# K and V projections by pairs of heads in the two row halves of TensorE, with attention in one block

**Trace summary.** One profiled execution on the slowest core, in us unless ns is written; L12 is line 12 of the kernel. 1 busy time (PEld: TensorE's weight loads), 2 busy tenths in 40 slices (PEclk: granted clock), 3 DMA queues, 4 the chain that ended last, 5 costly groups with the idle time before them and its releaser, 6 DMA issues. The chain is left out here.

```text
span 1102.3 us, 19028 instructions
## 1 busy us (share of the span) xinstructions
PE 998.3 (91%) x6952; PEld 889.6 (81%) x6952; DVE 696.8 (63%) x1529; ACT 487.4 (44%) x1048; POOL 518.6 (47%) x568
## 2 busy tenths in 40 slices
PE   7899999649999999999999799999999998629984
PEld 5688999527899999999999689999999998318773
DVE  3388888775576766856754487777877876461111
ACT  3465666233343333433322455656655654413330
POOL 1177778693011002001000077676776776636875
PEclk9899999969999999999999899999999999859997
DMA  9000000040202202102020000000000000945883
GB/s 284 9 1 2 1 1 1 2 139 15 78 6 73 77 1 77 43 33 77 1 77 1 8 1 1 1 1 2 1 1 1 1 1 1 306 152 149 210 207 46
DMA packets 49442, 57.63 MB, mean 52 GB/s; under 512 B 5000, under 2 KB 45520, under 8 KB 49360
## 3 DMA queue, kind: packets, MB, share of 16 engines
q1 hardware_dynamic: 43216, 48.15, 13.7%
q0 software_dynamic: 6144, 8.39, 4.3%
HBM read 43.95 MB, written 12.58 MB: 51 GB/s over the span
## 5 line engine op out<-in xcount | busy, mean ns | idle before, releaser
L1058 ACT ACTIVATE f0.hid<-banks,f0.b 128x512 f32<-128x512 f32 x128 | 88.3, 690 | 229.0 <-PE banks L935 224.9
L952 PE MATMUL banks<-f0.w_hi,f0.h_hi 128*128 128x256 f32 x512 | 145.8, 285 | 0.0
L952 PE MATMUL banks<-f0.w_hi,f0.h_lo 128*128 128x256 f32 x512 | 142.5, 278 | 0.0
L952 PE MATMUL banks<-f0.w_lo,f0.h_hi 128*128 128x256 f32 x512 | 142.2, 278 | 0.0
L92 POOL TENSOR_TENSOR wait_carry<-one 128x1 f32<-128x1 f32 x35 | 7.8, 223 | 270.6 <-DVE f0.xn L1124 148.3
L705 POOL TENSOR_TENSOR a1.pT_lo<-a1.pT,a1.pT_hi 128x640 fp32r<-128x640 f32 x64 | 100.4, 1569 | 72.5 <-ACT a1.pT L566 72.5
L1143 DVE CAST f0.h_hi<-f0.hid 128x512 fp32r<-128x512 f32 x128 | 55.8, 436 | 122.3 <-ACT f0.hid L1058 122.0
L935 PE MATMUL banks<-f0.xT_hi,f0.w_hi 128*128 128x512 f32 x256 | 101.1, 395 | 8.5 <-DVE f0.w_lo L1137 8.5
L935 PE MATMUL banks<-f0.xT_hi,f0.w_lo 128*128 128x512 f32 x256 | 101.7, 397 | 0.0
L935 PE MATMUL banks<-f0.xT_lo,f0.w_hi 128*128 128x512 f32 x256 | 101.4, 396 | 0.0
L952 PEld LDWEIGHTS banks<-f0.w_hi,f0.h_hi 128*128 128x128 f32 x512 | 96.3, 188 | 5.3 <-issue 1.1
(11 more groups left out here) (240 smaller groups left out, 2869.6 us busy)
## 6 DMA issues: line engine op xcount, KB each, us to landing
stage<-f_w SPq DMA_DIRECT2D x16, 1024.0 KB, 6.3
f1.w<-f_w SPq DMA_DIRECT2D x48, 256.0 KB, 4.1
x_res<-x_in SPq DMA_DIRECT2D x4, 1024.0 KB, 11.2
xn_rows<-f1.xn SPq DMA_DIRECT2D x4, 1024.0 KB, 9.7
out<-x_res SPq DMA_DIRECT2D x4, 1024.0 KB, 10.5
stage<-a_wqT SPq DMA_DIRECT2D x1, 1024.0 KB, 5.7
stage<-a_wo SPq DMA_DIRECT2D x1, 1024.0 KB, 8.2
a0.w_next<-a_wk SPq DMA_DIRECT2D x1, 768.0 KB, 8.2
```

What stands on the lines that cost most here:

```text
L952: mm = pe.matmul(y_of(i, t), ht[:, i % RING, bass.ts(t, P)], w2_of(wt, j, f), start=(f == 0 and n == 0 and t % 2 == 0), stop=(f == FT - 1 ...
L1058: act.activation(hid[:, i % 2, :], h_bank[i % 2][:], ACT.Gelu, bias=b1[:, j, f:f + 1]).then_inc(gelu_done, 1)
```

**Old kernel.**

| what | value |
|---|---|
| time, median of 3 runs | 1110.58 us (1106.4 to 1112.1) |
| the profiled execution | 1104.49 us, span 1102.3 us, mean granted clock 0.957 |
| busy in the span: TensorE, VectorE, ScalarE, GpSimd | 998.3, 696.8, 487.4, 518.6 us |
| first scores of a0 | 44.30 us |
| TensorE busy and granted clock, 0 to 40 us | 32.97 us, 1.00 |
| 40 to 50 us | 6.63 of 10 us, 0.66 |
| 50 to 60 us | 7.60 of 10 us, 0.83 |

**Computes.**

```python
def _L0_xattn_ref(x, context, Wq, Wk, Wv, Wo, bo):     # L1 the same with HEADS = 16
    HEADS = 8; DIM_HEAD = 64
    q = (x @ Wq).reshape(B, Nq, HEADS, DIM_HEAD)
    k = (context @ Wk).reshape(B, context.shape[1], HEADS, DIM_HEAD)
    v = (context @ Wv).reshape(B, context.shape[1], HEADS, DIM_HEAD)
    attn = jax.nn.softmax(jnp.einsum('bihd,bjhd->bhij', q, k) * SCALE, axis=-1)
    out = jnp.einsum('bhij,bjhd->bihd', attn, v).reshape(B, Nq, HEADS * DIM_HEAD)
    return out @ Wo + bo
...
x = x + _L0_xattn_ref(_layernorm(x), ctx_768, ...)     # phase a0
x = x + _L0_ffn_ref(_layernorm(x), ...)                # phase f0: 2 of 8 experts for each batch
x = x + _L1_xattn_ref(_layernorm(x), ctx_768, ...)     # phase a1
x = x + _L1_ffn_ref(_layernorm(x), ...)                # phase f1: 16 experts choose 64 tokens each
```

**Modification.** Two jobs of projection become one: the 192 context dimensions are three chunks of 64 instead of two of 96, the context stands twice (partitions 0 to 63 and 64 to 127), the weights of even pairs of heads lie in the lower half of the rows, those of odd pairs in the upper half, and the halves write two banks. K is projected as soon as its weights are there, V's are waited for apart. Queries' and output weights are loaded ahead of batch 0. The two blocks of an attention phase are one, in both layers; between a0's remaining projections stand the first setup products and the first two preps, on other PSUM banks. Statistics of batch 1 stand between the first evictions, those of batches 2 and 3 one tile a step in steps 0 to 7 and 8 to 15.

```diff
-            wk, wv = ex[0:CH, 0:2, 0:heads * DH], ex[0:CH, 2:4, 0:heads * DH]
-            w_next = sb("w_next", [CH, 2, 2, HEADS[1] * DH])
-            cT = sb("ctxT", [CH, 2, B * NC])
+            own_w = [ex[:, 2 * n:2 * n + 2, :].rearrange("p a j -> p (a j)")[:, 0:KC * pairs // 2 * P]
+                     .rearrange("p (c n) -> p c n", c=KC) for n in range(2)]
+            w_next = sb("w_next", [P, 2, KC, HEADS[1] // 4 * P])
+            cT = sb("ctxT", [P, KC, B * NC])
...
-        FIRST = [(("setup", 0, 0), (4, 5)), (("setup", 0, 1), (6, 7)), (("setup", 0, 2), (0,)), (("setup", 0, 3), (1,)),
-                 (("setup", 0, 4), (4,)), (("prep", 0), (3,)), (("prep", 1), (2,))]
+        FIRST = [(("setup", 0, 0), (4, 5)), (("setup", 0, 1), (0, 1)), (("setup", 0, 2), (4,)), (("setup", 0, 3), (5,)),
+                 (("setup", 0, 4), (0,)), (("prep", 0), (1,)), (("prep", 1), (4,))]
...
+        OWN = pairs if load else 0
+        NEXT = HEADS[1] // 2 if load else 0
+        OWN_BANKS, NEXT_BANKS = [(0, 1), (2, 3), (4, 5)], [(6, 7), (2, 3)]
+
+        def next_of_first(j):
+
+            return [m for m in range(NEXT) if m * len(FIRST) // NEXT == j]
+
+        def proj_banks(n, m):
+            return NEXT_BANKS[m % 2] if n else OWN_BANKS[m % 3]
...
-        with nc.Block() as block:
-            @block.sync
...
-                    for dst, src, done in ((cT[:], halves(ctxT_in), proj_in), (wk, halves(wk_in[0]), proj_in),
-                                           (wv, halves(wv_in[0]), proj_in), (w_next[:, 0], halves(wk_in[1]), next_in[0]),
-                                           batch(0),
-                                           (wqT, wqT_in.rearrange("(c p) n -> p c n", p=P), pr.weights_in[0]),
-                                           (wo, wo_in.rearrange("(c p) n -> p c n", p=P), pr.weights_in[0]),
-                                           (pr.ident[:], ident, ident_in), batch(1),
-                                           (w_next[:, 1], halves(wv_in[1]), next_in[1]), batch(2), batch(3)):
...
         block = ctx.enter_context(nc.Block())
+
+        @block.sync
...
+                for dst, src, done in ((cT[:], ctxT_in, own_in[0]), (own_w[0], wk_in[0], own_in[0]),
+                                       (own_w[1], wv_in[0], own_in[1]), (w_next[:, 0], wk_in[1], next_in[0]),
+                                       (wqT, wqT_in.rearrange("(c p) n -> p c n", p=P), pr.weights_in[0]),
+                                       (wo, wo_in.rearrange("(c p) n -> p c n", p=P), pr.weights_in[0]),
+                                       batch(0), (pr.ident[:], ident, ident_in), (w_next[:, 1], wv_in[1], next_in[1]),
+                                       batch(1), batch(2), batch(3)):
...
         @block.tensor
         def _(pe):
+            def project(n, m):
+
+                half, pp = divmod(m, HEADS[n] // 4)
+                w = w_next[:, half] if n else own_w[half]
+                if pp == 0:
+                    if n:
+                        pe.wait_ge(next_in[half], 16)
+                    else:
+                        pe.wait_ge(own_in[half], 16 if half else 32)
+                if n and m:
+                    reach(pe, proj_copied, 2 * (OWN + m - 1))
+                elif not n:
+                    reach(pe, proj_copied, 2 * (m - 2))
+                for c in range(KC):
+                    for odd in range(2):
+                        rows = slice(DH * odd, DH * odd + DH)
+                        mm = pe.matmul(pr.bank[proj_banks(n, m)[odd]][:, 0:B * NC], w[rows, c, bass.ts(pp, P)], cT[rows, c, :],
+                                       start=(c == 0), stop=(c == KC - 1))
+                mm.then_inc(proj_done, 1)
...
-            for use in first_preps():
-                misc(*use)
+            for m in range(OWN):
+                project(0, m)
+            for m in next_of_first(0):
+                project(1, m)
+            if load:
+                pe.wait_ge(proj_copied, 2 * OWN)
+            pe.wait_ge(pr.weights_in[layer], 32)
+            for n, use, banks, before in FIRST_USES:
+                if n:
+                    for m in next_of_first(n):
+                        project(1, m)
+                if load and use == ("prep", 0):
+                    pe.wait_ge(ident_in, 16)
+                misc(n, use, banks, before)
...
@@ (ScalarE)
+            for use in FIRST_USES:
+                for m in next_of_first(use[0]):
+                    project_copy(1, m)
+                if use[1] == ("setup", 0, SETUP - 1):
+                    for u in range(AHEAD):
+                        normalise(act, u)
                 misc(*use)
...
@@ (VectorE)
+            for use in FIRST_USES:
                 misc(*use)
+                if load and use[0] in (2, 3):
+                    for t in range(NT // 2):
+                        take_stats(dve, 1, (use[0] - 2) * NT // 2 + t)
+                if load and use[0] == 4:
+                    for t in range(NT):
+                        take_aggr(dve, 1, t)
             for s in range(STEPS):
+                if load and s == 0:
+                    take_mean(dve, 1)
...
                 for b in range(LATE, B):
-                    if s < NT:
-                        take_stats(dve, b, s)
-                    if s == NT + b - LATE:
+                    t = s - STATS_FROM * (b - LATE)
+                    if 0 <= t < NT:
+                        take_stats(dve, b, t)
+                    if 1 <= t <= NT:
+                        take_aggr(dve, b, t - 1)
+                    if t == NT + 1:
                         take_mean(dve, b)
```

More of the change, by code:

```diff
@@ L26 @@
 NC, DC = 77, 192
-CH = DC // 2
 DH = 64
+KC = DC // DH
 GH = 8
@@ L187, in attention_phase @@
         if load:
-            wk, wv = ex[0:CH, 0:2, 0:heads * DH], ex[0:CH, 2:4, 0:heads * DH]
-            w_next = sb("w_next", [CH, 2, 2, HEADS[1] * DH])
-            cT = sb("ctxT", [CH, 2, B * NC])
-            proj_in, next_in = sem("proj_in"), [sem("next_wk_in"), sem("next_wv_in")]
+            own_w = [ex[:, 2 * n:2 * n + 2, :].rearrange("p a j -> p (a j)")[:, 0:KC * pairs // 2 * P]
+                     .rearrange("p (c n) -> p c n", c=KC) for n in range(2)]
+            w_next = sb("w_next", [P, 2, KC, HEADS[1] // 4 * P])
+            cT = sb("ctxT", [P, KC, B * NC])
+            own_in, next_in = [sem("wk_in"), sem("wv_in")], [sem("next_wk_in"), sem("next_wv_in")]
             ident_in = sem("ident_in")
@@ L209, in attention_phase @@
         BARE, LATE = (0, 2) if load else (B - 1, B - 1)
+        STATS_FROM = NT
         bare_stats = sb("bare_stats", [P, B, NT, 6])
@@ L260, in used_before @@
             return uses[s - 1][1] if s else len(FIRST_USES)
-        def first_preps():
-            return [use for use in FIRST_USES if use[1][0] == "prep"]
         def by_parity(banks):
@@ L331, in take_stats, with take_aggr @@
             dve.bn_stats(bare_stats[:, b, t, :], pr.x[:, b * NT + t, :]).then_inc(bare_stats_done, 1)
+        def take_aggr(dve, b, t):
+            dve.wait_ge(bare_stats_done, (b - BARE) * NT + t + 1)
+            dve.bn_aggr(bare_mv[:, b, t, :], bare_stats[:, b, t, :]).then_inc(bare_mv_done, 1)
         def take_mean(dve, b):
-            dve.wait_ge(bare_stats_done, ((b + 1 if b < LATE else B) - BARE) * NT)
-            for t in range(NT):
-                dve.bn_aggr(bare_mv[:, b, t, :], bare_stats[:, b, t, :]).then_inc(bare_mv_done, 1)
             dve.wait_ge(bare_mv_done, (b + 1 - BARE) * NT)
@@ L356, in normalise @@
                            bias=pr.shift[:, i:i + 1]).then_inc(xn_ready, 1)
-        with nc.Block() as block:
-            @block.sync
[L360 to L368, removed]
-                    for dst, src, done in ((cT[:], halves(ctxT_in), proj_in), (wk, halves(wk_in[0]), proj_in),
-                                           (wv, halves(wv_in[0]), proj_in), (w_next[:, 0], halves(wk_in[1]), next_in[0]),
-                                           batch(0),
-                                           (wqT, wqT_in.rearrange("(c p) n -> p c n", p=P), pr.weights_in[0]),
-                                           (wo, wo_in.rearrange("(c p) n -> p c n", p=P), pr.weights_in[0]),
-                                           (pr.ident[:], ident, ident_in), batch(1),
-                                           (w_next[:, 1], halves(wv_in[1]), next_in[1]), batch(2), batch(3)):
[L377 to L466, removed]
-                if load:
-                    pool.memset(pr.one[:], 1.0)
-                    for b in range(BARE, LATE):
-                        take_rstd(pool, b)
@@ L472, in attention_phase, with _, batch @@
-        block = ctx.enter_context(nc.Block())
+        block = ctx.enter_context(nc.Block())
+        @block.sync
+        def _(sp):
+            if load:
+                x_in, ident, ctxT_in, wk_in, wv_in, wqT_in, wo_in = load
+                def batch(b):
```

(81 more changed lines are left out.)

**Forecast.** TensorE's instruction stream was taken to bound the kernel where the change acts. Terms of -6.9, -3.1, -0.5, -1, -1 and -0.5 sum to -13.0 us: 1110.6 to 1097.6 us, range 1090 to 1104.

**Effect.** Faster: a run takes 1.5% less time than it did.

The kernel now takes 1093.07 us (median of 4 runs, 1091.79 to 1096.44) against 1111.34 us (4 runs, 1106.4 to 1112.12): a ratio of 0.9845, 95% interval 0.9821 to 0.9869, or 18.3 us less. The profiled execution took 1091.79 us, span 1090.0 us.

The account below looks back on a forecast made before the run.

Parts of the forecast that it names:

- The main cause: Opening's K and V projections: 64-row products run side by side on both row halves, three quarters of the time, about -6.9 us.
- the two largest terms: In the opening: projections in row halves, about -6.9 us, and handover to first scores cut to one eviction chain, -3.1 us.
- the statistics: Late batches' statistics left TensorE 3.01 us busy of 5; spreading them returns about 1 us of the 2 idle.
- the start: Kernel's opening: waiting for wk instead of wv starts TensorE perhaps 0.5 us earlier.
- The rival, no overlap: Projections: halves do not overlap, six products a pair instead of four, +13.8 us, ending near 1118 us; chance of slower 0.05.
- The handover: Between blocks before the first scores: waiting and transposes shrink to one eviction chain, estimated at 1.7 us: -3.1 us.
- the clock: First scores ran at clock 0.50 for 3.30 us; without the long gap most of half returns: -1 us.
- The second attention phase: Its opening has the same handover but now waits for reused banks: -0.5 us.

**Why the prediction was right.**

The prediction was 1097.6 us (range 1090 to 1104, 13.0 us less than before); the kernel takes 1093.07, 18.3 us less. The main cause is the one foreseen: products of 64 rows run side by side in the two halves of TensorE's rows; with products of 96 rows put back alone, the kernel took 1101.07 us. The direction and the two largest terms held; the sum was too small, because two small terms, the statistics and the start, were worth more than twice what they were given.

- **The main cause: the row halves run side by side.** The prediction took a quarter off the projections, 6.9 us, because pairs of 64-row products would overlap. (Its 27.6 us of projections were 28.8 in the profile before: the last eight jobs, put at 8.46 us, took 9.6.) With full-height 96-row products put back alone, the kernel took 1101.07 us instead of 1093.07, all projections took TensorE 29.2 us instead of 22.4, and the first scores started at 40.3 instead of 33.1 us: 7 to 8 us of the 18, the largest part. An instruction of projection took 147 ns on average in halves and 284 ns at full height. The Trainium skill ("TensorEngine Tiling (Array Packing)", Key Properties) says that different tiles of the array can load and multiply in parallel; the trace agrees, 147 against 284 ns.
- **The rival, no overlap, near 1118 us, fell** by the same number, 147 ns. With the products ordered one half after the other, which was to show the price of no overlap, a job between full-height work took 2.45 us instead of 1.82 and the time was 1096.32 us: overlap went on wherever jobs followed each other.
- **The handover was right in size, but the boundary was only part of it.** The prediction expected the 4.78 us from the last projection to the first scores to shrink to one eviction chain of 1.7, which saves 3.1 us, and gave 1 us to the clock. The chain now takes 1.59 us, and the first scores run for 1.90 us at clock 1.00 instead of 3.30 at 0.50. With two blocks in the first attention phase (a0) again, the first scores came 5.57 us after the last product of the opening and the kernel took 1097.34 us, 4.3 us more. But with one block and only the first transposes moved behind the projections it still took 3.84 us and 1096.65 us: TensorE idled 0.95 and 1.28 us, and the first scores ran at clock 0.50 for 3.40 us. So of the 4.0 us by which the two blocks lengthen this stretch, 2.25 come from the lack of other products for TensorE while ScalarE normalises and evicts the first tiles, and 1.7 from the boundary. a0's last scores started at the same time in both runs (186.3 and 186.4 us, against 182.5), since the one with one block had a slower first step (7.4 against 6.0 us, at the lower clock throughout). The intervals of the times overlap with that of the kernel after (0.9832 to 0.9894 and 0.983 to 0.9917 against 0.9821 to 0.9869), so these stage times carry the reading.
- **The start was undersized**: estimated at 0.5 us, it was 1.26 us (6.55 to 5.29). The first product now waits for the load of K's weights and no longer for that of V's, as the trace names them; no run put the old wait back alone.
- **The statistics were undersized**: 1 us was read from one stretch of 5 us in which TensorE was busy 3.01 us. Two steps of the loop in a row (a tile each) were affected. With the old statistics back alone those two took 13.1 us instead of 9.7, TensorE idled 2.45 us in them, and the loop over the tiles, from its sixth step on and all at clock 1.00, took 2.5 us longer; the time, 1094.72 us, does not separate it from the kernel after. In the kernel before, the step behind these two also ran partly at the lower clock (0.73) and took 6.31 us, 6.34 in its second profile, against 4.93 at clock 1.00 with the old statistics put back. These 1.4 us no run restored.
- **The second attention phase was given 0.5 us; what it was worth is not shown.** From its first set-up product to that of the next pass it took 12.60 and 14.04 us in the two profiles of the kernel before, and 12.57 after. After the change TensorE waits 0.72 us for VectorE to free the reused banks, and the 16 products behind that take 3.68 us instead of 1.94 in the first profile; but in the second profile they took 3.63 us too, without that wait. The first scores, at clock 1.00 instead of 0.50, return what is lost.
- **What is left.** At a0's last scores the kernel before is 15.8 us behind by its first profile and 18.5 by its second. Put back one at a time, the full-height products cost 5.8 us there (188.3 against 182.5), the late transposes or the two blocks 3.9. But these runs are compared with a profile of the kernel after whose third to fifth steps ran partly at the lower clock (15.25 us), while theirs took 13.8 us at 1.00. At equal clock in these steps the prices are 7.2 and 5.3 us. With 2.5 for the statistics and 1.3 for the start that makes 16.3, less the 1.4 us that the slow steps cost the kernel after in its own profile: 14.9 of the 15.8 us. The rest, 0.9 us, is smaller than the 1.4 us of the slow step named above, and than the 1.05 us by which the first 48 products differ between runs that share them (8.26 to 9.31 us). The slow steps are no property of one kernel: the two profiles of the kernel before took 13.87 and 15.17 us for them. These two differ by 7.9 us in span, in every stage, with a mean granted clock of 0.957 and 0.953; what made them differ, and so why the medians are 18.3 us apart and not the 12.7 of the first pair of profiles, stays open.

**What to carry to other kernels.**

A contraction of 192 was better cut here in three chunks of 64, two jobs abreast in the two halves of the rows and in banks of their own, than in two chunks of 96 that leave rows empty: check in the trace that the mean spacing of the instructions halves. Put other TensorE work between the normalisation, the transpose and the eviction of the first tiles, and look for that before blaming a boundary alone. When one stretch of a trace shows an engine held up, look at the stretches beside it before pricing it. Compare stages of two profiles only where their granted clocks agree: here a stretch of three steps at 0.89 instead of 1.00 hid 1.4 us of the prices.

**What the runs showed of the hardware that was not expected.**

With products ordered one half after the other, the starts in the trace alternate between the next job on one half (14.05, 14.31 us) and the rest of the job before it on the other (14.16, 14.42 us): products for different halves did not start in the order in which the kernel issues them. The trace does not show whether the compiled program kept that order.

A copy of 128x8 on VectorE took 0.99 us (77.82 us, with the old statistics put back) while GpSimd's subtraction of 128x640 (77.20 us, 1.58 us long) was running, and ended with it; the same copy took 0.16 us at 81.65 us in the kernel after, as one GpSimd operation ended (81.70 us) and before the next began (82.02). The Trainium skill ("SBUF — State Buffer", Who interferes with whom) says that VectorE's copies can contend with GpSimd for a shared pair of ports, which one engine holds for a whole instruction while the other waits; the trace agrees, 0.99 against 0.16 us. Here bunched small copies cost more than their own length.
